# Layer 0, second half: logits moved ahead of its A product, ranking interleaved with the additions of x

## The diff under test

TensorE computes logits(1) directly behind the first half's A product, transposes them after the second half's first A product, and runs the second half's fourth A product after `experts_out(0)`; the transposes of the second half's gates come after the second block of `base0(1)` instead of in the third. VectorE's `gating` becomes `ranks` and `gate_values`, interleaved with the additions of x, and `gated(0)` comes ahead of `ranks(1)`. `split_b1` and the low part of the layer-1 weights (`w1_lo`) move behind additions of x. All four `lo_x(0, ...)` come after `gated(1)`. ScalarE's order follows.

```diff
--- before.py
+++ after.py
@@ -515,19 +515,20 @@
             for k in range(KD):
                 h_of(0, k)
             pe.wait_ge(x0_lo, 2 * KD)
-            for k in range(KD):
-                h_of(1, k)
-                if k == 0:
-                    transpose_gates(0)
             logits(1)
+            transpose_gates(0)
+            h_of(1, 0)
+            transpose_logits(1)
+            h_of(1, 1)
+            h_of(1, 2)
             pe.wait_ge(b0_lo, 1)
             experts_out(0)
-            transpose_logits(1)
+            h_of(1, 3)
             for o in range(KD):
                 pe.wait_ge(x_added, o + 1)
                 for k in range(KD):
                     base0(1, k, o)
-                    if o == KD - 2 and k == 1:
+                    if o == 1 and k == KD - 1:
                         transpose_gates(1)
             experts_out(1)
 
@@ -955,11 +956,11 @@
             sc.wait_ge(w1_in, 16)
             hi(w1_split[:, 0:KD * D], w1_raw).then_inc(w1_hi, 1)
             gating(0)
+            copy_logits(1)
+            gated(0)
+            gating(1)
             split_b1()
-            gated(0)
-            copy_logits(1)
             split_x(0, range(KD))
-            gating(1)
             sc.wait_ge(const_in, 16)
             nc.scalar.activation(unused, ident[:, 0:1], ACT.Silu)
             gated(1)
@@ -1062,7 +1063,7 @@
             def over_e(ap):
                 return ap.to_broadcast([P, HB, E])
 
-            def gating(h):
+            def ranks(h):
 
                 lgp = bank[h][:, 0:HB * 2 * E].rearrange("p (i n) -> p i n", i=HB)
                 ve.wait_ge(logits_done, h + 1)
@@ -1080,6 +1081,10 @@
                 if h == 1:
                     ve.wait_ge(exp_done, 1)
                 v.tensor_tensor(gap, top1, top2, ALU.subtract).then_inc(ratio_ready, 1)
+
+            def gate_values(h):
+
+                worth_b = worth.unsqueeze(1).to_broadcast([P, HB, E])
                 link(v.tensor_tensor(is_max, lg_rest, over_e(top2), ALU.is_equal))
                 link(v.tensor_tensor(is_max, is_max, worth_b, ALU.mult))
                 link(v.tensor_reduce(best, is_max, AX_X, ALU.max))
@@ -1266,19 +1271,21 @@
             link(v.tensor_tensor(lang_bias, expert.unsqueeze(1).to_broadcast([P, BATCH, E]),
                                  lang_f.unsqueeze(2).to_broadcast([P, BATCH, E]), ALU.is_equal))
             link(v.tensor_scalar_mul(lang_bias, lang_bias, LANG_BIAS))
-            gating(0)
+            ranks(0)
+            gate_values(0)
+            gated(0)
+            ranks(1)
+            add_x(0, 0)
+            gate_values(1)
+            add_x(0, 1)
             split_b1()
-            gated(0)
+            add_x(0, 2)
+            add_x(0, 3)
             ve.wait_ge(w1_hi, 1)
             lo(w1_split[:, KD * D:2 * KD * D], w1_raw, w1_split[:, 0:KD * D]).then_inc(w1_lo, 1)
+            gated(1)
             for o in range(KD):
-                add_x(0, o)
-            gating(1)
-            lo_x(0, 0)
-            lo_x(0, 1)
-            gated(1)
-            lo_x(0, 2)
-            lo_x(0, 3)
+                lo_x(0, o)
             ve.wait_ge(bias1_in, 16)
             for o in range(KD):
                 add_x(1, o)
```

## What the kernel has to compute

```
base = einsum('btd,od->bto', x, W)
logits = einsum('btd,ed->bte', x, Wr) + LANG_BIAS * one_hot(language_ids)
topw, topi = top_k(logits, 2)
gates = sum(one_hot(topi) * softmax(topw)[..., None], axis=-2)
h = einsum('btd,erd->bter', x, A)
lora_out = einsum('bter,bte,eor->bto', h, gates, B)
x = x + base + SCALING * lora_out
x = x + (x @ W1.T + b1) + LoRA_1(x)      # layer 1, adapters gathered by id
x = x + down(silu(gate(x)) * up(x))      # layer 2, each with a gathered LoRA
x = x + LoRA_3(x)
```

## Where the time went without the edit

| | before |
|---|---|
| median of 3 runs | 288.41 us (288.01 to 291.41) |
| the profiled execution's own time | 286.94 us |
| its span | 284.8 us |
| PE busy | 274.4 us (96%) |
| DVE busy | 207.7 us (73%) |
| ACT busy | 134.3 us (47%) |
| POOL busy | 145.8 us (51%) |
| granted clock | 0.995 |

### One profiled run, no edit

One profiled execution on the slowest core, in us unless ns is written; L12 is line 12 of the kernel. 1 busy time (PEld: TensorE's weight loads), 2 busy tenths in 40 slices (PEclk: granted clock), 3 DMA queues, 4 the chain that ended last, 5 costly groups with the idle time before them and its releaser, 6 DMA issues.

```text
span 284.8 us, 4208 instructions
## 1 busy us (share of the span) xinstructions
PE 274.4 (96%) x1333; PEld 227.2 (80%) x1333; DVE 207.7 (73%) x295; ACT 134.3 (47%) x198; POOL 145.8 (51%) x230
## 2 busy tenths in 40 slices
PE   7999969999999999999999999999999999999993
PEld 5677748888888778888888888888888888888881
DVE  2686998599996499969976886858559469555352
ACT  4662513444468735654555555535275445333202
POOL 0044799605310387699658343308799643344200
PEclk9999999999999999999999999999999999999998
DMA  6966662750600023553333323005962321323003
GB/s 161 373 205 200 187 155 94 204 147 36 197 6 0 0 76 83 163 163 110 95 122 113 124 84 115 3 0 132 238 186 74 110 76 37 110 81 143 0 0 147
DMA packets 18815, 32.41 MB, mean 114 GB/s; under 512 B 5354, under 2 KB 7018, under 8 KB 18410
## 3 DMA queue, kind: packets, MB, share of 16 engines
q1 hardware_dynamic: 17898, 30.65, 36.7%
q0 software_dynamic: 896, 1.51, 2.0%
HBM read 29.53 MB, written 4.85 MB: 121 GB/s over the span
## 4 chain that ended last, share of the span: by engine, by line
PE 74%; DVE 6%; ACT 3%; issue 1%; DVEq 0%
PE bank L424 21%; PE bank L425 20%; PE bank L426 20%; PE bank L436 6%; PE bank L443 5%; ACT tgu_stack L802 2%; DVE t_raw L1056 1%; PE bank L778 1%; DVE x_sum L1119 1%; DVE xc L1056 1%; PE bank L785 1%; DVE hg L1097 0%; DVE b L1056 0%; DVE t_t L1056 0%; DVE t_own L1132 0%
## 5 line engine op out<-in xcount | busy, mean ns | idle before, releaser
L1481 POOL TENSOR_TENSOR s<-s,s 128x512 f32<-128x512 f32 x11 | 19.3, 1757 | 48.7 <-ACT s L906 48.7
L424 PE MATMUL bank<-actv,dns 128*128 128x512 f32 x88 | 34.5, 392 | 0.0
L425 PE MATMUL bank<-actv,dns 128*128 128x512 f32 x88 | 34.5, 392 | 0.0
L426 PE MATMUL bank<-actv,dns 128*128 128x512 f32 x88 | 34.2, 389 | 0.0
L1056 DVE TENSOR_TENSOR dns<-dn_raw,dns 128x512 fp32r<-128x512 f32 x22 | 15.7, 711 | 20.9 <-ACT dns L802 20.9
L1407 POOL TENSOR_TENSOR wraw<-wraw 128x256 f32<-128x256 f32 x33 | 29.5, 907 | 0.9
L802 ACT ACTIVATE dns<-dn_raw 128x512 fp32r<-128x512 f32 x22 | 13.8, 628 | 29.8 <-PE bank L426 22.2
L1056 DVE TENSOR_TENSOR ws<-wraw,ws 128x1792 fp32r<-128x1792 f32 x11 | 22.7, 2066 | 1.1 <-ACT ws L802 1.1
L1455 POOL CAST adn<-adn_raw 128x64 fp32r<-128x64 f32 x22 | 10.1, 461 | 25.7 <-PE bank L436 25.7
L1469 POOL TENSOR_TENSOR wraw<-wraw 128x256 f32<-128x256 f32 x11 | 11.4, 1038 | 18.2 <-DMA wraw<-in_w 18.0
L1056 DVE TENSOR_TENSOR gs<-gs_raw,gs 32x1024 fp32r<-32x1024 f32 x11 | 19.9, 1813 | 0.3
(11 more groups left out here) (187 smaller groups left out, 754.8 us busy)
## 6 DMA issues: line engine op xcount, KB each, us to landing
wraw<-in_w SPq DMA_DIRECT2D x22, 256.0 KB, 2.9
gs_raw<-b_tiles SPq DMA_DIRECT2D x44, 128.0 KB, 2.8
dn_raw<-in_w SPq DMA_DIRECT2D x22, 256.0 KB, 2.7
x_sum<-in_xt SPq DMA_DIRECT2D x8, 256.0 KB, 6.8
out_t<-x_sum SPq DMA_DIRECT2D x8, 256.0 KB, 2.3
b_tiles<-in_l2b SPq DMA_DIRECT2D x8, 176.0 KB
w_raw<-in_w SPq DMA_DIRECT2D x4, 256.0 KB, 6.7
w_raw<-in_w SPq DMA_DIRECT2D x1, 1024.0 KB, 9.1
```

Of the source, the lines that this page charges most:

```text
L424: nc.tensor.matmul(psum, w_hi_, x_hi_, start=start, stop=False, skip_group_check=True)
L425: nc.tensor.matmul(psum, w_hi_, x_lo_, start=False, stop=False, skip_group_check=True)
L426: return nc.tensor.matmul(psum, w_lo_, x_hi_, start=False, stop=stop, skip_group_check=True)
L1481: nc.gpsimd.tensor_tensor(s5, s5, s7, ALU.add).then_inc(s57_done, 1)
```

## On the chip

The kernel now needs 1.1% more time.

| | before | after |
|---|---|---|
| median of 9 runs each | 287.77 us (284.88 to 291.41) | 290.75 us (289.03 to 291.63) |
| ratio to before | | 1.0109, 95% interval 1.0076 to 1.0142 |
| span of the profiled execution | 284.8 us | 287.3 us |
| PE busy | 274.4 us (96%) | 275.6 us (96%) |
| granted clock | 0.995 | 0.998 |

The changed kernel is about 3.1 us slower (0.0109 x 287.77), 2.5 us in the profiled pair. The profiled execution of the changed kernel, 289.03 us, is the fastest of its nine, so the pair shows less than the usual loss.

The account below looks back on a forecast made before the run. TensorE, busy 96% of the span, was taken to bound the stage; -2.6 + 1.4 + 1.2 of exposed wait + 0.5 beyond gave about +0.5 us. Forecast 288.8 us, between 286.4 and 291.0, with 0.94 for within 2%.

Parts of the forecast that it names:

- The queue: SyncE's DMA queue: weights' low part ends near 40.5 us, gathering 10 us later, gs_raw issued 62.5 to 66 us, additions 71.5 to 72.5.
- The stage of layer 0: TensorE around the second half's gates: the 2.61 us hole goes, two small waits appear, net about -1.2 us.
- my case for the other side: gs tiles land soon enough not to hold up VectorE, the whole stage keeps its 1.5 us, kernel takes 286.9 us.
- The sum: Whole kernel: -2.6 + 1.4 + 1.2 of exposed wait + 0.5 beyond, about +0.5 us.
- exposed wait: Before the additions of layer 1's second half, held up by late gs_raw: +1.2 us.
- 0.5 beyond: After those additions, where the chain to 95 us runs mostly on VectorE and ScalarE: +0.5 us more.

## Afterwards

### Why the prediction was right in its course and too small in its sum

The forecast was +0.4 us (288.8 against 288.41; its terms add up to +0.5), within 286.4 to 291.0; measured was 1.0109 of before, +3.1 us, with a median of 290.75 us near the upper end of the range. The way and the range held, the size did not.

**The main cause.** The change moves the splits of b1 and of the layer-1 weights behind other work on VectorE: they end at 37.06 and 40.50 us instead of 24.88 and 30.03 us. SyncE's program waits for both in order and has the gathering of the layer-2 B tiles behind them, which starts at 44.28 instead of 33.82 us. `gs_raw` is issued from 63.53 us, ScalarE waits for it 2.03 and 1.13 us, and VectorE's first additions of layer 1's second half start 1.39 us later (72.16 against 70.77 us), although TensorE began layer 1 1.03 us earlier. The third tile of layer-2 weights is loaded behind `gs_raw`, so GpSimd sums it from 72.06 instead of 63.66 us, beside VectorE's chain, whose stretch up to the first `u` of layer 2 takes 25.58 instead of 24.46 us. With the gathering alone issued ahead of the two waits, and all compute engines in the changed order, the kernel took 286.48 us, 0.9956 of before. In the kernel before, two versions that differ only in SyncE's program, gathering early or late, took 285.02 and 288.82 us.

**Step by step.**

- *The queue (held).* I had the low part of the layer-1 weights ready near 40.5 us, the gathering 10 us later, `gs_raw` issued from 62.5 to 66 us and landed by 69 us, and the additions at 71.5 to 72.5 us. It was 40.50 us, 10.5 us, 63.5 to 67.1 us, and 72.16 us; ScalarE's second split, which waits for the last of `gs_raw`, started at 69.81 us.
- *The stage of layer 0 (mis-sized).* TensorE waited 2.6 us for the second half's gates before the change. I took this hole as gone for new waits of about 1.3 us, a net of -1.2 us; my case for the other side, 286.9 us, used 1.5 us for the same gain. The new waits were 0.36 and 1.48 us in the profiled execution (2.48 us for the second in another). The first matmul of the second half's stage started 0.58 us earlier for reasons ahead of the change, and layer 1 started at 48.11 instead of 49.14 us, so the stage gave 1.03 - 0.58 = 0.45 us. I had left out that the gates' copies, 0.63 us by themselves, still ran beside GpSimd's tensor operations: 1.77 us, with an addition of x waiting behind them. The old hole was largely that too: when GpSimd's sums were kept off the gates in the old order, it was 0.99 us.
- *The sum (the step that failed).* I added TensorE's gain in layer 0 (-2.6 + 1.4 = -1.2) to an "exposed wait" of +1.2 and 0.5 beyond, and got +0.5 us. But 1.2 us is the middle of 71.5 to 72.5 us less 70.77, the old start of VectorE's additions. A start given as a time holds TensorE's gain already, so the gain was counted twice. Before the change TensorE ran without a gap from 41.71 us to these additions and set their start; in the three profiled executions in which it did so they came 21.63 us after TensorE began layer 1. From its new start, 48.11 us, TensorE would have been ready for them at 69.74 us by that interval, an estimate; they started at 72.16 us. The exposed wait was therefore 2.42 us and not 1.2, and the profiled difference closes: -1.03 + 2.42 + 1.12 = +2.51 us. My own 71.5 to 72.5 us for the additions, with 0.5 beyond, already said +1.2 to +2.2. TensorE's gain is not worthless by itself: in the kernel before with the gathering issued early, TensorE began layer 1 1.74 us sooner and the additions came 1.74 us sooner. It is lost where another wait ends later. That was the late `gs_raw` in the changed kernel, and VectorE's own splits, lengthened beside GpSimd, when the changed kernel had the gathering early and GpSimd's placing of the layer-1 A stack late: TensorE began layer 1 1.91 us sooner than without that delay, and the kernel took 286.59 us against 286.48.
- *"0.5 beyond" (mis-sized, without a mechanism).* I had put 0.5 us on what follows the additions. It was 1.12 us, from these additions to the first `u` of layer 2. Every operation of VectorE that GpSimd's sums lengthened from 0.68 to about 1.22 us added some 0.56 us: two such operations between the additions and `u` go with 24.46 us, three with 25.11, four with 25.58, six with 26.74. From the first `u` to the end it is 189.5 to 189.8 us in all eight profiled executions. I had not followed what stands behind `gs_raw` in the queue. With the third weight tile loaded ahead of `gs_raw`, the two operations right behind the additions were short again, but later ones were long; the stretch shrank by 0.46 us and the kernel's time, 289.24 us, is not clearly apart from the changed kernel's. That part of the cause rests on the traces.
- *The new order by itself.* At the same early gathering the changed order took 286.48 us and the old one 285.02, and it began layer 1 and the additions behind it 1.49 us later (48.89 against 47.40, 70.52 against 69.03 us): its gates' copies took 2.21 us beside GpSimd, and TensorE waited 0.35 and 2.02 us where the old order waited 0.99. The intervals of the ratios overlap (0.9912 to 0.9999, 0.9820 to 0.9976), so this loss is probable and not settled. One effect of the late queue helps and hides part of its price: the second weight tile's sums on GpSimd no longer lie on the gates' copies.

The late queue costs more than one profiled pair shows. In a second profiled execution of the changed kernel the additions started at 73.80 us, six operations behind them were long, and the span was 290.1 us. At a mean granted clock of 0.996 or more, four executions of the changed kernel took 289.03 to 290.11 us, where ten of the kernel before have a median of 286.2 us.

The early gathering took the kernel before from 287.92 to 285.02 us in the median, but only 1.1 us off the profiled span. The mean granted clock goes with the rest. Of 25 executions of the kernel before, the 15 with a mean granted clock of 0.986 to 0.992 have a median of 288.69 us, and the 10 with 0.996 or more one of 286.2 us. The four executions with the early gathering all had 0.995 or more, and 1.2 us is what they gain on those ten, close to the 1.1 us of the profiled spans. Whether those four kept the clock because the hole of 2.61 us had shrunk to 0.99 stays open; four executions are few.

The rows themselves show how VectorE and GpSimd held each other up: splits with two SBUF inputs went from 0.68 to 1.22 us beside GpSimd's sums, while additions that read one input from PSUM kept 0.68 to 0.74 us beside the same sums (78.23 us in the changed kernel, GpSimd busy from 77.84 us). The Trainium skill, "SBUF — State Buffer", section "Who interferes with whom", says that a VectorE instruction with two SBUF inputs contends with a GpSimd instruction that reads SBUF and one with at most one such input (outside the two-port modes) does not. The splits and the additions agree with it, at 1.22 and 0.74 us. The copies of the gates have one input, in SBUF, and took 1.77 to 2.84 us beside GpSimd's tensor operations against 0.63 and 0.64 us without them; whether they ran in a two-port mode no run here shows. Nor is VectorE always the one that waits: beside its 2.33 us split of the layer-1 weights it was a GpSimd operation that took 2.66 us instead of some 0.7.

### What to carry to other kernels

Before work is moved back on a compute engine, list who waits for its semaphores in every ordered queue, a DMA queue above all, and follow what is issued behind that wait; here two splits of 0.68 and 2.33 us held 16 us of gathering. Where two paths meet, take the later arrival and not the sum of both terms: a gain of 1.74 us on TensorE came through in full while TensorE was the last to arrive, and gains of 1.03 and 1.91 us were lost where the last to arrive was a DMA or VectorE. State a wait against the new arrival, not the old one. A later load also moves the work that consumes it; look at what GpSimd will then run beside VectorE.

### What the runs showed of the hardware

TensorE's granted clock fell behind a wait in three profiled executions, and in others not. Falls in the last 5 us of the span, where TensorE has nothing left to do, are left aside (0.71 there in the kernel before). In the changed kernel with the third weight tile loaded ahead of `gs_raw`, it was 0.65 from 38 to 42 us, and TensorE's timeline shows, behind a wait of 2.04 us, the slow matmuls and their return:

```profile
37.35 0.79 PE L426 MATMUL bank<-xb,w_split 128*128 128x512 f32 x1 [2.04 <-DVE x_sum L1128]
37.95 0.63 PE L427 MATMUL bank<-xb,w_split 128*128 128x512 f32 x1
...
40.88 0.40 PE L428 MATMUL bank<-xb,w_split 128*128 128x512 f32 x1
```

They follow each other by 0.43 us instead of 0.23, about the lower of the two levels (1.2 against 2.4 GHz), for some 3 us, and layer 1 started at 50.54 us, 1.65 us later than in the changed kernel with the gathering ahead, which had a wait of 2.02 us in the same place and no fall. The other two falls came behind waits of 2.31 us (the kernel before with the queue held late, 0.50 from 84 to 86 us) and 2.55 us (the second profile of the changed kernel, 0.52 in the same stretch). There was none behind 2.48 us in that second profile and none behind the 2.61 us of the kernel before. So a wait of TensorE may cost more than its length in one execution and not in the next. What decides it was not tested. The executions of the kernel before divide by their mean granted clock: 288.69 us in the median at 0.986 to 0.992, 286.2 us at 0.996 or more. Only the profiled ones show where the clock fell.
